# Delta rule: the second value head's tokens are scaled by ScalarE instead of VectorE, and the next head's key products stand ahead of the third output projection

## The chip, the cores and the metric

One core of a Trainium2 chip runs the whole program. The metric is the device time of one execution in microseconds (us), given as the median of three runs.

## The reference, cut to what matters

The program is one decoder layer: a gated delta rule, a cross attention with quantised operands, and a feed-forward part with a 2-of-4 selection. Only the delta rule is touched. x is 4 x 256 x 256 (batch, tokens, width), there are 16 key heads, and each has two value heads; a head is 128 wide.

```python
qkvz = (hidden_states @ W_qkvz).reshape(Bb, Ss, NUM_K, 2 * DK + 2 * RATIO * DV)
...
mixed = jax.nn.silu(jnp.transpose(conv, (0, 2, 1)))      # 4 taps along the tokens, on q, k and v
...
q = _l2norm(q) * DK ** (-0.5)
k = _l2norm(k)
def step(state, inp):
    qt, kt, vt, gt, bt = inp
    state = state * jnp.exp(gt)[..., None, None]
    pred = jnp.einsum('bhk,bhkv->bhv', kt, state)
    delta = (vt - pred) * bt[..., None]
    state = state + kt[..., None] * delta[..., None, :]
    out = jnp.einsum('bhk,bhkv->bhv', qt, state)
    return (state, out)
...
core = core * jax.lax.rsqrt(var + EPS) * norm_weight * jax.nn.silu(z)
return core.reshape(Bb, Ss, VAL_DIM) @ W_out
```

The kernel doesn't normalise the keys; it multiplies the values by the key's length (`nk`, one number per token and batch) and puts the rest into other factors. That multiplication is what the change moves.

## The kernel before

The delta rule is worked in chunks of 128 tokens (two chunks c, 0 and 1), all four batches b side by side. The outer loop goes over the 16 key heads n ("rounds"). A round does two things at once on every engine: the solve, state and output of head n, and the preparation (projections, convolution, token turns) of head m = n + 1. The body of a round is written out by hand for each engine, with pieces of both streams in an interleaved order, and `each_head` calls it: heads 0 and 1 are written out, heads 2 to 13 are six passes of a loop whose body holds two heads, and heads 14 and 15 are written out. So the instruction stream jumps back five times, after heads 3, 5, 7, 9 and 11.

TensorE's products for the preparation go to two PSUM banks, `pj0` and `pj1`, used strictly in turn; the list `ROUND_USES` fixes who has which turn. A new use waits on `pj_free` until the reader of the use before has emptied the bank. In that list the four value-token turns `vt00, vt01, vt10, vt11` end a round (value head, chunk), and `k0, k1` begin the next one: `vt10` and `k0` share `pj0`, `vt11` and `k1` share `pj1`. `v_tokens` (L480 to L486) makes a value-token turn on TensorE: four 128 x 128 transposes. `keep_v` (L952 to L957) empties it on VectorE: one 128 x 512 multiplication by `nk` into `Vt`. `piece` (L439 to L449) makes one half of a projection; tile 0 is the keys (`k0`, `k1`), tile 1 the queries.

The output of a head goes out by four calls of `project_out` (L601 to L613), one for each chunk and value head. I call them out1 to out4: (0,0), (0,1), (1,0), (1,1). Each writes two PSUM banks `ob0` and `ob1`, two batches each, and `add_x` (L1045 to L1056) on VectorE adds them to x, scaled by the row's `rr`. `project_out` waits on `out_free` until `add_x` of the call before has read the bank. `rr` comes from `rms`, half on VectorE (L1026, L1029) and a square root on ScalarE (L813).

At the end of a round the engines have, in order:

- TensorE: the turns `vt10` and `vt11`, out3 of head n; and in the next round's body `k0`, `k1`, then out4 of head n, then the query products, then `first_t` (L502), with which the next head's solve begins.
- VectorE: `rms` for the groups of chunk 1, `add_x` for out2, `keep_v` twice (`vt10`, `vt11`), `add_x` for out3; next round: two taps of the key convolution (L929), `add_x` for out4, the third tap.
- ScalarE: `keep_yT` (L817) for the two groups of chunk 1, `rms` (L813) for the same; next round: `keep_raw` (L754, L755), which copies `k0` and `k1` out of PSUM for the convolution.

SyncE loads the next but one head's weights (`wk`, L379) as soon as the last gate product of a round has been made.

Of the kernel before, what the change touches and what calls it, by code (L numbers as in the profile page):

```python
# [20 lines left out]
NC = S // P  # L21
# [206 lines left out]
def phase_delta_rule(nc, sem, x_sb, xnT, consts, G_all, B_all, EG_all, lane_dram, dram):  # L228


    with ExitStack() as ctx:
# [200 lines left out]
        def _(pe):  # L432
# [47 lines left out]
            def v_tokens(m, h, c):  # L480
                ps, full = fill(m, f"vt{h}{c}")
                pe.wait_ge(silu_done, 4 * m + 3 + h)
                vT = conv[2 + h][:].rearrange("p b s -> p (b s)")
                for b in range(B):
                    last = nc.tensor.transpose(v3(ps)[:, b, :], vT[:, toks(c, b)], ident)
                last.then_inc(full, 1)  # L486
# [146 lines left out]
            for h in range(HV):  # L633
                for c in range(NC):
                    v_tokens(0, h, c)

            def body(n, j, par, stage, stage2):
                m, mp = n + 1, 1 - par
                mj = j + 1 if par else j
                if stage:  # L640
                    piece(m, mj, mp, 0, 0)
                    piece(m, mj, mp, 0, 1)
                if not (isinstance(n, int) and n == 0):
                    project_out(n - 1, j, 1 - par, 1, 1)
                if stage:
                    piece(m, mj, mp, 1, 0)
                    piece(m, mj, mp, 1, 1)
                for g in range(NG):
                    first_t(n, g)
                gates_z(n, par, 0)  # L650
                for g in range(NG):
                    level_x(n, par, g, 4)
                if stage:
                    kq_tokens(m, mp, "kt", 0)
                    kq_tokens(m, mp, "kt", 1)
                for g in range(NG):
                    level_tw(n, g, 4)
                if stage:
                    segment_sums(m, 0)
                    segment_sums(m, 1)  # L660
                    products(m, mp, "KK", 0)
                    products(m, mp, "KK", 1)
                    segment_sums(m, 2)
                    segment_sums(m, 3)
                for g in range(NG):
                    level_x(n, par, g, 5)
                    turn_t(n, g, 5)
                if stage:
                    piece(m, mj, mp, 2, 0)
                    piece(m, mj, mp, 2, 1)  # L670
                for g in range(NG):
                    level_tw(n, g, 5)
                gates_z(n, par, 1)
                for g in range(NG):
                    turn_t(n, g, 6)
                    level_x(n, par, g, 6)
                gates_z(n, par, 2)
                for g in range(HV):
                    level_tw(n, g, 6)
                if stage:  # L680
                    piece(m, mj, mp, 3, 0)
                for g in range(HV):
                    solve(n, par, g)
                for g in range(HV, NG):
                    level_tw(n, g, 6)
                if stage:
                    piece(m, mj, mp, 3, 1)
                for g in range(HV):
                    outputs(n, g)
                if stage:  # L690
                    kq_tokens(m, mp, "qt", 0)
                    kq_tokens(m, mp, "qt", 1)
                for g in range(HV):
                    state(n, par, g)
                if stage:
                    products(m, mp, "QK", 0)
                    products(m, mp, "QK", 1)
                for g in range(HV, NG):
                    from_state(n, par, g, kT)
                gates_z(n, par, 3)  # L700
                for g in range(HV, NG):
                    from_state(n, par, g, qT)
                for g in range(HV, NG):
                    solve(n, par, g)
                for g in range(HV):
                    turn(n, g)
                if stage:
                    v_tokens(m, 0, 0)
                for g in range(HV, NG):
                    outputs(n, g)  # L710
                project_out(n, j, par, 0, 0)
                if stage:
                    v_tokens(m, 0, 1)
                for g in range(HV, NG):
                    turn(n, g)
                project_out(n, j, par, 0, 1)
                if stage:
                    v_tokens(m, 1, 0)
                    v_tokens(m, 1, 1)
                project_out(n, j, par, 1, 0)  # L720
                if not stage:
                    project_out(n, j, par, 1, 1)
# [3 lines left out]
        def _(act):  # L726
# [41 lines left out]
            def silu(m, par, tile):  # L768
                act.wait_ge(conv_step, 12 * m + 3 * (tile + 1))
                flat = conv[tile][:].rearrange("p b s -> p (b s)")  # L770
                out = (kT[par][:], qT[par][:], flat, flat)[tile]
                nc.scalar.activation(out, flat, ACT.Silu).then_inc(silu_done, 1)
# [42 lines left out]
            def keep_yT(n, g):  # L815
                act.wait_ge(g_full[g], n * G_STEPS[g // HV] + YT_STEP[g // HV])
                nc.scalar.activation(YT[g][:], v3(bank[g]), ACT.Copy, scale=normw[:, 0:1]).then_inc(yT_ready[g], 1)  # L817

            def decays(m, par, g):
                ps, free = full(m, f"E{g}")  # L820
                reach(act, y_ready[g], m - 1)
                last = nc.scalar.activation(E[par][g][:], v3(ps), ACT.Exp)
                if g < HV:
                    last = nc.scalar.activation(last_e[par][g][:], v3(ps)[:, :, P - 1], ACT.Exp)
                last.then_inc(free, 1)
# [26 lines left out]
                keep(0, "QK", c, QK)  # L852
            for tile in range(2, 4):
                silu(0, 0, tile)

            def body(n, j, par, stage, stage2):
                m, mp = n + 1, 1 - par
# [51 lines left out]
                    keep_yT(n, g)  # L909
                for g in range(HV, NG):  # L910
                    rms(n, g)
            each_head(act, body)

        @block.vector
        def _(dve):
# [115 lines left out]
            def right_side(n, par, g):  # L1031

                h = g % HV
                dve.wait_ge(g_full[g], n * G_STEPS[1] + KS_STEP)
                nc.vector.tensor_tensor(R[g][:], v3(bank[g]), per_b(egk[par], 1, h), ALU.mult).then_inc(r_ready[g], 1)
                dve.wait_ge(r_ready[g], 2 * n + 1)
                nc.vector.tensor_tensor(R[g][:], Vt[par][:, h, 1], R[g][:], ALU.subtract).then_inc(r_ready[g], 1)
# [28 lines left out]
            convolve(0, 0, 2)  # L1066
            convolve(0, 0, 3)
            q_numbers(0, 0)
            for h in range(HV):
                for c in range(NC):  # L1070
                    keep_v(0, 0, h, c)

            def body(n, j, par, stage, stage2):
                m, mp = n + 1, 1 - par
# [69 lines left out]
                for g in range(HV, NG):  # L1144
                    rms(n, par, g)
                add_x(n, 0, 1)
                if stage:
                    keep_v(m, mp, 1, 0)
                    keep_v(m, mp, 1, 1)
                add_x(n, 1, 0)  # L1150
                if not stage:
                    add_x(n, 1, 1)
# [1195 lines left out]
```

## Time and profile before

| | |
|---|---|
| median of 3 runs | 2904.11 us (2903.82 to 2907.34) |
| the profiled execution | 2916.45 us |
| its span, first to last instruction | 2914.7 us |
| busy share of the span: PE, DVE, ACT, POOL | 87%, 77%, 65%, 22% |
| mean granted TensorE clock | 0.952 |
| from 100 to 1370 us (heads 0 to 15): PE busy | 1190.33 of 1270 us |

PE, DVE, ACT, POOL and SP are the engines TensorE, VectorE, ScalarE, GpSimd and SyncE; PEld is TensorE's loading of weights. A row of the timeline gives start, length, engine, source line, operation, output <- input, shapes and how many instructions were merged; in brackets stands how long the engine idled before it and what it waited for. "issue" is idle time in which the engine waited for nothing that the profile shows. A float32 product counts as two matmul instructions, so x8 are four products.

### The profile page before, as it was taken

The page shows a single profiled execution, that of the slowest core. Times are in us where ns is not written, and L with a number is a line of the kernel's source. Part 1 is how long each engine was busy: PE and PEld are TensorE (multiplying, and loading weights), DVE is VectorE, ACT ScalarE, POOL GpSimd, SP SyncE. Part 2 cuts the span into 40 slices and gives each one's busy share as a digit, 9 for nine tenths or more (in the row PEclk, how much of TensorE's full clock was granted, in tenths as well). Part 3 has the DMA queues.
Part 4 walks back from the last instruction along what each step waited for, and adds up shares of the span by engine and source line. Part 5 has one row for each costly group of instructions (what it writes and reads, how often), then busy time and mean ns, then how long its engine had stood idle before and what let it go on. Part 6 is the DMA issues. An engine that isn't in the chain of part 4 may idle for free. (4 is left out here: it accounts for less than half of the span.)

```text
span 2914.7 us, 63654 instructions
## 1 busy us (share of the span) xinstructions
PE 2529.9 (87%) x21550; PEld 1698.4 (58%) x21550; DVE 2253.8 (77%) x4558; ACT 1899.2 (65%) x4303; POOL 639.2 (22%) x963
## 2 busy tenths in 40 slices
PE   4899999999999999997883789989898989899777
PEld 3677777787777777786442344444444444444444
DVE  4577776666666776774996899989898989899756
ACT  3555545565555545552562699989898989899822
POOL 1444444433334444430660000000000000000000
PEclk7999999999999999998996899999999999999889
DMA  2000011010010011101330799999999999999810
GB/s 49 15 21 23 22 23 23 20 23 20 12 23 21 22 23 23 23 9 33 95 100 17 145 198 190 194 193 194 181 195 178 197 182 198 183 200 200 176 46 13
DMA packets 931984, 269.67 MB, mean 93 GB/s; under 512 B 885300, under 2 KB 924984, under 8 KB 930872
## 3 DMA queue, kind: packets, MB, share of 16 engines
q1 hardware_dynamic: 931640, 265.20, 46.2%
q8 instruction: 202, 3.31, 0.5%
q14 instruction: 142, 1.16, 0.1%
HBM read 43.72 MB, written 15.08 MB: 20 GB/s over the span
## 5 line engine op out<-in xcount | busy, mean ns | idle before, releaser
L1954 DVE TENSOR_REDUCE gmax<-a_ps 128x1 f32<-128x512 f32 (+1 forms) x1664 | 1003.4, 662 | 82.6 <-PE a_ps L1851 81.0
L1929 ACT ACTIVATE prob<-e_ps,bias,a_sq 128x1024 int16<-128x1024 f32 (+1 forms) x896 | 982.2, 1097 | 95.4 <-PE e_ps L1861 94.3
L1851 PE MATMUL a_ps<-K,Q 128*128 128x512 bf16 (+1 forms) x1664 | 571.7, 382 | 18.3 <-DMA a_sq<-sq_all 14.8
L1861 PE MATMUL e_ps<-K,Q 128*128 128x512 bf16 (+1 forms) x1664 | 510.3, 383 | 83.0 <-ACT prob L1929 46.5
L929 DVE SCALAR_TENSOR_TENSOR conv<-raw,cw,conv 128x1024 f32<-128x1024 f32 x192 | 255.7, 1333 | 94.2 <-ACT conv L755 92.3
L1861 PEld LDWEIGHTS e_ps<-K,Q 128*128 128x128 bf16 x1664 | 136.6, 98 | 289.6 <-ACT prob L1929 201.7
L1877 PEld LDWEIGHTS o_ps<-V,pT 128*128 128x128 f16 (+1 forms) x6528 | 228.4, 96 | 127.0 <-issue 44.7
L1877 PE MATMUL o_ps<-V,pT 128*128 128x16 bf16 (+1 forms) x6528 | 233.0, 170 | 40.4 <-DMA pT<-prob 39.8
L447 PE MATMUL pj<-xnT,wk 128*128 128x512 f32 x512 | 247.1, 624 | 23.1 <-issue 12.1
L1851 PEld LDWEIGHTS a_ps<-K,Q 128*128 128x128 bf16 x1664 | 153.6, 98 | 170.9 <-DVE gmax L1954 46.1
L754 ACT COPY raw<-pj 128x512 f32<-128x512 f32 x128 | 74.8, 584 | 247.2 <-PE pj L447 247.2
L1233 POOL TENSOR_TENSOR R<-T,last_e 128x512 f32<-128x512 f32 x32 | 32.6, 1039 | 671.4 <-DVE T L991 671.4
L447 PEld LDWEIGHTS pj<-xnT,wk 128*128 128x128 f32 x512 | 97.1, 198 | 123.3 <-issue 105.6
L1929 ACT ACTIVATION_READ_ACCUMULATOR prob<-e_ps,bias,a_sq 128x1 f32 x896 | 167.7, 187 | 0.0
L458 PE MATMUL pj<-wk,xnT 128*128 128x256 f32 x512 | 125.3, 388 | 0.0
L1225 POOL TENSOR_TENSOR lane_w<-lane_w,lane_t 128x15 f32<-128x15 f32 (+7 forms) x240 | 104.1, 434 | 38.1 <-DVE T L991 20.5
L1218 POOL TENSOR_TENSOR lane_t<-lane_w,lane_n 128x15 f32<-128x15 f32 (+7 forms) x240 | 100.8, 420 | 36.7 <-DMA lane_n<-lane_n_dram 17.8
L1053 DVE SCALAR_TENSOR_TENSOR x_sb<-ob,rr,x_sb 128x256 f32<-128x256 f32 x256 | 106.0, 475 | 2.9 <-PE ob L610 2.8
L765 ACT ACTIVATE sz<-pj 128x512 f32<-128x512 f32 x64 | 38.0, 593 | 103.6 <-PE pj L458 103.6
L458 PEld LDWEIGHTS pj<-wk,xnT 128*128 128x128 f32 x512 | 92.9, 191 | 11.9
L967 DVE TENSOR_SCALAR X<-bank 128x128 f32<-128x128 f32 x64 | 18.7, 292 | 98.9 <-PE bank L518 98.9
L1534 PE MATMUL kv_ps<-wkv,cxT 128*128 128x512 f32 (+1 forms) x204 | 93.5, 601 | 0.4 <-DVE Vf L1624 0.4
(251 smaller groups left out, 4592.4 us busy)
## 6 DMA issues: line engine op xcount, KB each, us to landing
wk<-in_L_attn_W_qkvz SPq DMA_DIRECT2D x16, 768.0 KB, 4.4
K<-k_parts SPq DMA_DIRECT2D x16, 600.4 KB, 6.9
k_parts<-k3T SPq DMA_DIRECT2D x25, 384.0 KB, 4.3
cx<-in_ctx SPq DMA_DIRECT2D x25, 256.0 KB, 4.2
pT<-prob SPq DMA_TRANSPOSE x384, 4.0
wo<-in_L_attn_W_out SPq DMA_DIRECT2D x16, 256.0 KB, 2.9
lane_n_dram<-NT SPq DMA_DIRECT2D x256, 8.0 KB, 1.5
V<-Vq SPq DMA_DIRECT2D x16, 204.0 KB, 7.4
```

The lines of the kernel that those rows point to most:

```text
L447: last = nc.tensor.matmul(ps[:], wk[par][:, k, col:col + P], xnT[:, k, hf * 512:(hf + 1) * 512], start=(k == 0), stop=(k == KD - 1))
L458: last = nc.tensor.matmul(ps[:, b * HV * P:(b + 1) * HV * P], xnT[:, k, toks(c, b0 + b)], wk[par][:, k, 2 * P + HV * P:WCOLS], start=(k == ...
L929: nc.vector.scalar_tensor_tensor(conv[tile][:], raw[tile % 2][:, :, tap:tap + S], cw[par][:, tile, tap:tap + 1], conv[tile][:], ALU.mult, ...
L1053: last = nc.vector.scalar_tensor_tensor(rows, ob[b // 2][:, b % 2, :], rr[g][:, b:b + 1], rows, ALU.mult, ALU.add)
L1218: nc.gpsimd.tensor_tensor(product, lane_w[:, 0:r, j:j + 1].broadcast_to([P, r, t]), lane_n[:, j:j + 1, r:SUB].broadcast_to([P, r, t]), ALU ...
L1225: last = nc.gpsimd.tensor_tensor(lane_w[:, 0:r, r:SUB], lane_w[:, 0:r, r:SUB], product, ALU.subtract)
L1534: last = nc.tensor.matmul(kv_ps[c][0:rows, :], cxT[i % 2][c][:, kk, 0:rows], wkv[:, kk, :], start=(kk == 0), stop=(kk == KD - 1))
L1851: nc.tensor.matmul(a_ps[(i % UNITS + k) % ARING][:, 0:ga(k).stop - ga(k).start], Q[hp][:, t * P:(t + 1) * P], K[hp][:, ga(k)], start=True, ...
L1861: last = nc.tensor.matmul(e_ps[(i + k) % 2][:, s - lo:e - lo], Q[hp][:, t * P:(t + 1) * P], K[hp][:, s:e], start=True, stop=True)
L1877: last = nc.tensor.matmul(o_ps[:, 0:HD], pT[parity(i)][0:keys, c, :].bitcast(F16), V[hp][0:keys, c, :], start=(c == 0), stop=(c == CH - 1))
L1929: nc.scalar.activation(prob[parity(i)][:, ge(k)], e_ps[(i + k) % 2][:, 0:ge(k).stop - ge(k).start], ACT.Exp, bias=bias[parity(i)][:, 0:1], ...
L1954: nc.vector.tensor_reduce(gmax[parity(i)][:, k:k + 1], a_ps[(i % UNITS + k) % ARING][:, 0:ga(k).stop - ga(k).start], AX_X, ALU.max).then_i ...
```

## The change

Three edits. The scaling of `vt10` and `vt11` goes from VectorE to ScalarE, where one instruction can scale by only one number per partition, so that a turn takes four instructions, one per batch; they stand at the end of ScalarE's round, behind `rms`. The products `k0` and `k1` go from the start of a round's body on TensorE to the end of the body before, ahead of out3. VectorE's `right_side`, which reads `Vt`, gets a wait for ScalarE's part of it.

```diff
@@ TensorE @@
+            piece(1, 0, 1, 0, 0)
+            piece(1, 0, 1, 0, 1)
 
             def body(n, j, par, stage, stage2):
...
-                if stage:
-                    piece(m, mj, mp, 0, 0)
-                    piece(m, mj, mp, 0, 1)
...
                     v_tokens(m, 1, 0)
                     v_tokens(m, 1, 1)
+                if stage2:
+                    piece(n + 2, j + 1, par, 0, 0)
+                    piece(n + 2, j + 1, par, 0, 1)
                 project_out(n, j, par, 1, 0)
@@ ScalarE @@
+            def keep_v(m, par, h, c):
+                ps, free = full(m, f"vt{h}{c}")
+                act.wait_ge(nk_ready, m + 1)
+                for b in range(B):
+                    last = nc.scalar.activation(Vt[par][:, h, c, b, :], v3(ps)[:, b, :], ACT.Copy, scale=nk[:, c, b:b + 1])
+                last.then_inc(free, 1)
...
+            for c in range(NC):
+                keep_v(0, 0, 1, c)
...
                 for g in range(HV, NG):
                     rms(n, g)
+                if stage:
+                    keep_v(m, mp, 1, 0)
+                    keep_v(m, mp, 1, 1)
@@ VectorE @@
             def right_side(n, par, g):
+                kept(n, f"vt{h}1")
...
-            for h in range(HV):
-                for c in range(NC):
-                    keep_v(0, 0, h, c)
+            for c in range(NC):
+                keep_v(0, 0, 0, c)
...
                 add_x(n, 0, 1)
-                if stage:
-                    keep_v(m, mp, 1, 0)
-                    keep_v(m, mp, 1, 1)
                 add_x(n, 1, 0)
```

On TensorE, at the end of the second head of the loop's body, the four rows of `k0` and `k1` (L447) come in front of out3 (L610):

```order
 L485 MATMUL pj<-consts,conv 128x128 [waits silu_done,pj_free1]
 L485 MATMUL pj<-consts,conv 128x128 x3
+L65 ISA
+L447 MATMUL pj<-xnT,wk 128x512 [waits wk_in1,pj_free0]
+L447 MATMUL pj<-xnT,wk 128x512
+L447 MATMUL pj<-xnT,wk 128x512 [waits pj_free1]
+L447 MATMUL pj<-xnT,wk 128x512
 L65 ISA [waits yT_ready2]
 L610 MATMUL ob<-wo,YT 128x256 [waits out_free]
```

The turns `vt10` and `vt11` (L485) are now followed by `k0`, whose wait `pj_free0` is given by the reader of `vt10`. In the same place a little later, around the loop's jump (L360), they are gone:

```order
 L360 REGISTER_ALU
 L360 COMPARE_AND_BRANCH
-L447 MATMUL pj<-xnT,wk 128x512 [waits wk_in1,pj_free0]
-L447 MATMUL pj<-xnT,wk 128x512
-L447 MATMUL pj<-xnT,wk 128x512 [waits pj_free1]
-L447 MATMUL pj<-xnT,wk 128x512
 L610 MATMUL ob<-wo,YT 128x256 [waits out_free,yT_ready3]
 L610 MATMUL ob<-wo,YT 128x256
```

Nothing but the jump is left between out3 and out4 on TensorE. On ScalarE, the end of the loop's body before, from the two `keep_yT` to the first copy of the next round:

```order
L817 ACTIVATE YT<-bank,normw 128x512 [waits g_full2]
L817 ACTIVATE YT<-bank,normw 128x512 [waits g_full3]
L813 ACTIVATE rr<-rr 128x4 [waits rr_step2]
L813 ACTIVATE rr<-rr 128x4 [waits rr_step3]
L360 REGISTER_ALU
L360 COMPARE_AND_BRANCH
```

And the same place after (line numbers are two higher there):

```order
L819 ACTIVATE YT<-bank,normw 128x512 [waits g_full3]
L815 ACTIVATE rr<-rr 128x4 [waits rr_step2]
L815 ACTIVATE rr<-rr 128x4 [waits rr_step3]
L731 REGISTER_ALU
L825 ACTIVATE Vt<-pj,nk 128x128 [waits nk_ready,pj_full0]
L825 ACTIVATE Vt<-pj,nk 128x128 x3
L825 ACTIVATE Vt<-pj,nk 128x128 [waits nk_ready,pj_full1]
L825 ACTIVATE Vt<-pj,nk 128x128 x3
L360 REGISTER_ALU
L360 COMPARE_AND_BRANCH
```

The eight scalings stand behind both square roots of `rms`, which wait for VectorE's `rr_step`.

## Rows read from the trace of the kernel before

**Rows 1.** Waits, 100 to 1370 us: who waited for whom, total, times, longest.

```profile
PE ob L610 <- DVE x_sb L1053: 29.6, 22, 1.9
PE pj L447 <- issue: 12.1, 5, 2.8
```

**Rows 2.** Timeline of PE, end of head 6 (no jump): vt10/vt11, out3, k0/k1, out4, first_t.

```profile
655.16 1.04 PE L485 MATMUL pj<-consts,conv 128*128 128x128 f32 x8
658.07 1.99 PE L610 MATMUL ob<-wo,YT 128*128 128x256 f32 x8 [1.87 <-DVE x_sb L1053]
659.90 3.60 PE L447 MATMUL pj<-xnT,wk 128*128 128x512 f32 x8
663.34 1.89 PE L610 MATMUL ob<-wo,YT 128*128 128x256 f32 x8
...
668.50 1.91 PE L502 MATMUL bank<-consts,W 128*128 128x128 f32 x16
```

**Rows 3.** Timeline of PE, ends of heads 5 and 7 (with the jump).

```profile
574.27 2.94 PE L610 MATMUL ob<-wo,YT 128*128 128x256 f32 x8 [1.88 <-DVE x_sb L1053]
578.74 5.30 PE L447 MATMUL pj<-xnT,wk 128*128 128x512 f32 x8 [1.53 <-issue]
...
737.55 2.40 PE L610 MATMUL ob<-wo,YT 128*128 128x256 f32 x8 [1.89 <-DVE x_sb L1053]
742.28 5.44 PE L447 MATMUL pj<-xnT,wk 128*128 128x512 f32 x8 [2.34 <-issue]
...
752.73 1.91 PE L502 MATMUL bank<-consts,W 128*128 128x128 f32 x16
```

**Rows 4.** Windows: length; busy PE, PEld, DVE, ACT, POOL; granted PE clock, DMA, GB/s.

```profile
100.00:1370.00 1270.00, 1190.33 (x9840) 978.03 (x9838) 867.78 (x1705) 679.62 (x1924) 510.36 (x824) 0.99 0.09 19
...
742.30:745.60 3.30, 3.30 (x4) 1.49 (x5) 0.00 (x0) 0.00 (x0) 2.13 (x5) 0.50 0.02 5
493.20:496.50 3.30, 3.30 (x8) 2.67 (x9) 2.71 (x6) 0.00 (x0) 3.14 (x4) 0.51 0.00 0
```

**Rows 5.** Timeline of DVE and ACT, end of head 6.

```profile
657.14 1.66 DVE L1053 SCALAR_TENSOR_TENSOR x_sb<-ob,rr,x_sb 128x256 f32<-128x256 f32 x4
657.22 0.20 ACT L813 ACTIVATE rr<-rr 128x4 f32<-128x4 f32 x1 [1.13 <-DVE rr L1029]
...
658.72 1.28 DVE L957 TENSOR_TENSOR Vt<-pj,nk 128x512 f32<-128x512 f32 x2
...
664.74 2.61 DVE L929 SCALAR_TENSOR_TENSOR conv<-raw,cw,conv 128x1024 f32<-128x1024 f32 x2 [3.18 <-ACT conv L755]
```

**Rows 6.** Tile attT (after attention), ns min/median/max; then one pair in the timeline.

```profile
L2080 ACT ACTIVATE attT<-at_ps,sv_col x16: 359/364/368, 2765.7 to 2778.1; 128x128 f32<-128x128 f32 x16
2765.72 0.62 ACT L2080 ACTIVATE attT<-at_ps,sv_col 128x128 f32<-128x128 f32 x2 [7.57 <-PE at_ps L2054]
```

**Rows 7.** Timeline of PE and DVE, end of head 15: out3, its add_x, out4.

```profile
1359.77 1.97 PE L610 MATMUL ob<-wo,YT 128*128 128x256 f32 x8 [0.28 <-DVE x_sb L1053]
1360.98 1.67 DVE L1053 SCALAR_TENSOR_TENSOR x_sb<-ob,rr,x_sb 128x256 f32<-128x256 f32 x4 [0.57 <-PE ob L610]
1362.00 1.97 PE L610 MATMUL ob<-wo,YT 128*128 128x256 f32 x8 [0.27 <-DVE x_sb L1053]
```

**Rows 8.** Timeline of POOL across the jump after head 7.

```profile
728.92 4.93 POOL L1169 TENSOR_TENSOR gm<-consts,gk 128x512 f32<-128x512 f32 x4
733.82 1.27 POOL L1183 TENSOR_TENSOR AT<-E,consts 128x512 f32<-128x512 f32 x1
```

**Rows 9.** Timeline of PE, end of head 14: out3 and out4.

```profile
1307.55 1.97 PE L610 MATMUL ob<-wo,YT 128*128 128x256 f32 x8 [1.10 <-DVE x_sb L1053]
1310.31 1.97 PE L610 MATMUL ob<-wo,YT 128*128 128x256 f32 x8 [0.80 <-DVE x_sb L1053]
```

**Rows 10.** SP's issue of the weights in head 6; all issues, KB, us to landing.

```profile
640.98 0.40 SPq L379 DMA_DIRECT2D wk<-in_L_attn_W_qkvz  x1
wk<-in_L_attn_W_qkvz SPq DMA_DIRECT2D x16, 768.0 KB, 4.4
```

## Prediction

> **What bounds the kernel now.** I read the page's busy shares first, then the waits of the stretch that holds the sixteen heads, then the timeline of TensorE at the ends of heads, since only these are touched. In that stretch TensorE is busy for 1190 of 1270 us [rows 4], so a head costs what TensorE's work costs plus its few holes. In the waits [rows 1] the reader is to see two of these holes: the output projections wait for VectorE's add_x (29.6 us in 22 cases), and the key products wait five times for nothing that the profile shows (12.1 us). The timeline tells where they lie. At an ordinary end of a head [rows 2] TensorE finishes the turns vt10 and vt11 at 656.2, is idle for 1.87 us until add_x of out2 has emptied its bank, and then runs out3, k0 and k1, out4 and the query products without a gap; first_t begins 10.43 us after out3 did (668.50 - 658.07). Where the loop jumps back [rows 3] a second hole lies between out3 and k0: 2.34 us after head 7, 1.53 us after head 5, 12.1 us over the five jumps. Behind it k0 and k1 take 5.44 us instead of 3.60 us. The windows say why [rows 4]: the granted clock is 0.50 there (the 1.2 GHz level), against a mean of 0.99 over all heads (the 2.4 GHz level, with short falls). So after a jump first_t comes 15.18 us after out3's start (752.73 - 737.55), 4.75 us more than without. The clock can also fall after the 1.87 us hole alone: at 493.20 it is 0.51 through all of out3, with no jump near [rows 4], and out3 took 2.94 and 2.40 us instead of 1.99 us after heads 5 and 7 [rows 3]. That makes three ends out of the fourteen at which k0 and k1 are moved (heads 0 to 13: five with a jump, nine without).
>
> **The change, part by part. The scalings on ScalarE.** VectorE loses 1.28 us a head [rows 5], but it did them while TensorE was in out3, so this time was hidden and nothing is won by it. What matters is when the banks come free, because k0 now stands behind them. ScalarE reaches the scalings after the last rms, which it starts at 657.22 [rows 5], so it begins them at about 657.35. The same operation on the same shape, 128 x 128 from PSUM with a scale per partition, is in the trace: 0.364 us each, and 0.62 us for two, so 0.26 us from one to the next [rows 6]. Four take 3 x 0.26 + 0.364 = 1.14 us: vt10 is free at 658.5, vt11 at 659.5. TensorE starts some 0.08 us after a release (add_x's second of four ends near 657.99, out3 starts at 658.07 [rows 2, 5]), so k0 starts at about 658.57, which is 0.5 us later than out3 did. The hole that k0 was put into is not filled: it grows from 1.87 to 2.4 us, because the release on which it ends now comes from ScalarE behind rms. I bound this at 0 (a turn in VectorE's 0.64 us [rows 5]) to +0.8 us (one more handover such as the 0.28 us of [rows 7]) and keep the value of the same operation.
>
> The Trainium skill, page "ScalarE: Activation LUTs", section "What ACT_TABLE_LOAD costs", gives an ACTIVATE 186 ns plus 0.833 ns an element, 93 ns for each pointer operand, and an overlap of 93 ns. By that one scaling would be 0.386 us and four 1.27 us (an estimate from that page), and the sum below would be 14 x 0.13 = 1.8 us higher; the trace's 0.364 us decides.
>
> **Key products ahead of out3.** The same instructions in another order, but k0 and k1 stood between out3 and out4 and covered add_x of out3, which must empty a bank before out4 may write it. Now out4 follows out3 at once. The end of head 15 shows that already [rows 7]: add_x starts 1.21 us after out3, out4 2.23 us after it, where 1.72 us would do without a wait (668.50 - 663.34 less 3.44 for two halves of a projection [rows 2]). That is +0.5 us. The sum for an ordinary end: 0.5 + 0.5 = +1.0 us (bounds 0.5 to 1.3), nine times, +9.0 us. A hole of 2.4 us in place of 1.87 us will also let the clock fall more often. A fall costs 1.7 us (3.68 us for out3 at 493, from its window's 0.51, against 1.99 us), and it met three ends in fourteen; I take one or two more among the nine, +2 us (bounds 0 to 4).
>
> **At the five jumps** the order helps. In front of the jump there are now k0, k1 and out3, 5.2 us of TensorE's work with no wait in it after vt11 is free, where there was out3 alone. Whether this work hides the jump depends on when its time starts. Two rows say that it doesn't start when the engine has run dry. After head 5 out3 ran slow, 2.94 us, and the hole shrank to 1.53 us; after head 7 it took 2.40 us and the hole was 2.34 us: k0 started 4.47 and 4.73 us after out3 began in both cases [rows 3]. And POOL crosses the same jump without any hole, under four gm operations of 4.93 us in all [rows 8]. If the time to k0 counts from the last wait before the jump (out3's second bank, about 0.75 us after its start), it is some 4 us; after the change it counts from vt11's release at 1.5 us past the old start of out3, so out4 can start at about 5.5 to 6 us, and by then out3 hasn't been cleared by add_x anyway (0.5 + 3.55 + 2.15 = 6.2 us). The jump is then hidden, the end costs what an ordinary one does (+1.0 us), and 4.75 - 1.0 = 3.7 us are won, less about 0.7 us for the falls of the clock that the first hole still brings: 3.0 us, five times, -15 us (bounds 0.1 to 3.9 us each). VectorE's own jump, so far hidden under its wait for the keys (3.18 us even at an ordinary end [rows 5]), stays hidden if it is no longer than TensorE's.
>
> The Trainium skill, page "Perfetto Trace Analysis", section "Sequencer Loop", says that the sequencer pushes engine instructions into a queue, where they wait, and deals with control instructions itself. By that alone the jump would have been hidden before as well; the holes of rows 3 say that it was not. That the hole got shorter behind the slower out3 fits the rule.
>
> **The rest.** At the end of head 14 no key products move, but VectorE's scalings no longer stand in front of add_x of out3: out4 comes 2.23 us after out3 instead of 2.76 us [rows 7, 9], -0.5 us. Before head 0 ScalarE needs 2.2 us for two turns where VectorE needed 1.3 us; TensorE has the query products and a load ahead of it there, 0 to +1 us, taken as 0. The weights for k0 are issued at 640.98 and land in 4.4 us [rows 10], 13 us before k0 now needs them: nothing. The extra wait in right_side is long satisfied when it is reached: nothing.
>
> **Sum:** +9.0 + 2.0 - 15.0 - 0.5 = -4.5 us on the profiled execution's 2916.45 us (span 2914.7 us and 1.75 us around it), so 2912 us there. That execution lies 12.3 us above the median of the runs shown; nothing in the change depends on the difference, so I put the sum on the median: 2899.6, say 2900 us.
>
> **The rivals.** *The jump stays open.* The jump's time counts from the last instruction done, not from the last wait; then out4 begins 2.4 us after out3 ends, the clock falls for out4 and the query products, and a jump wins only 0.1 us. The sum is +9 + 2 - 0.5 - 0.5 = +10 us, 2914 us: slower. It decides as soon as a jump's hole stays above 1.7 us, for then five jumps give back less than the 9 us of the ordinary ends. For it speaks that k0's 5.44 us had an idle engine in front; against it rows 3 and 8. Chance 0.2. *The clock stays up.* With 5.2 us of dense work between the two holes it falls at no jump, and no more often at ordinary ends; with the ordinary ends at 0.8 us this is +7.2 - 5 x 3.7 - 0.5 = -12 us, 2892 us. For it speaks that eleven of fourteen ends keep it now; against it that the first hole grows. Chance 0.12. *The two halves cancel for a different reason:* a jump on VectorE or ScalarE, hidden until now, comes out behind out3's add_x and eats half of what TensorE's jump frees, 1.5 us each: -4.5 + 7.5 = +3 us, 2907 us. Chance 0.13. The forecast keeps 0.55.
>
> **How the numbers follow.** No change can be told below 0.2%, 5.8 us. Around the forecast the bounds of its terms spread it by some 5 us either way, so of its 0.55 about 0.21 is faster by more than that, 0.33 within, 0.01 slower. The open jump adds 0.16 slower and 0.04 within, the steady clock 0.12 faster, the cancelling 0.11 within and 0.02 slower. Faster 0.33, same 0.48, slower 0.19. The range from 2890 to 2913 us takes in all cases but the tails of the open jump and of the steady clock; the forecast's own range is 2894 to 2906 us.
>
> **What would show it.** At an ordinary end the new profile should have k0 starting some 2.4 us after vt11, released by ScalarE's Vt; out4 2.2 us after out3, released by add_x; first_t 11.4 us after the time at which add_x of out2 frees its bank. At the five jumps the wait marked issue should be gone from k0 and be under 1 us, if anything, before out4. The forecast is wrong if k0 starts at once behind vt11 (then it is faster by far), or if the issue waits still add up to 10 us, now before out4.

## The result, and the profile after

The changed kernel takes 2917.81 us (median of 18 runs, 2911.25 to 2925.69); the kernel before, run beside it, 2908.6 us (18 runs, 2903.82 to 2923.56, a little above the 2904.11 us of the first three). The ratio is 1.003, with a 95% interval from 1.0017 to 1.0042: slower by 0.3%, some 9 us. The forecast was 2900 us and faster by 0.15%; the time lies above its range and the sign is wrong.

What the change does is done in the sixteen heads. I measure them from head 0's turn vt10 to the end of the last add_x, in the one profiled execution of each kernel; the first two rows are of the kernel before, the others of the changed one (start, length, engine, line, operation, tiles).

```profile
167.70 1.04 PE L485 MATMUL pj<-consts,conv 128*128 128x128 f32 x8
1363.21 1.67 DVE L1053 SCALAR_TENSOR_TENSOR x_sb<-ob,rr,x_sb 128x256 f32<-128x256 f32 x4 [0.56 <-PE ob L610]
```

```profile
168.49 1.04 PE L485 MATMUL pj<-consts,conv 128*128 128x128 f32 x8
1371.62 1.67 DVE L1068 SCALAR_TENSOR_TENSOR x_sb<-ob,rr,x_sb 128x256 f32<-128x256 f32 x4 [0.56 <-PE ob L610]
```

That is 1197.2 us before (1363.21 + 1.67 - 167.70) and 1204.8 us after: +7.6 us. The profiled executions as wholes differ by only 1.5 us (2916.45 and 2917.95 us), mainly because what comes behind the heads, which the change doesn't touch, took 1549.8 us before and 1542.9 us after. I call the first figure the head time below; it covers the same heads on the same data in every kernel here, and leaves out the attention behind them, whose own time moves from kernel to kernel (last section). It comes from one execution of each kernel, the medians from many.

The waits from 100 to 1380 us of the changed kernel answer to [rows 1]:

```profile
PE pj L447 <- ACT Vt L825: 33.2, 14, 2.4
PE ob L610 <- DVE x_sb L1068: 3.4, 11, 1.1
```

The five waits for nothing ahead of the keys are gone, and so are nearly all the waits of the output projections. In their place all fourteen moved key products wait for ScalarE's scalings, 33.2 us. TensorE at the end of head 6, beside [rows 2]:

```profile
658.74 1.04 PE L485 MATMUL pj<-consts,conv 128*128 128x128 f32 x8
662.21 5.25 PE L447 MATMUL pj<-xnT,wk 128*128 128x512 f32 x8 [2.43 <-ACT Vt L825]
667.29 3.99 PE L610 MATMUL ob<-wo,YT 128*128 128x256 f32 x16
671.12 3.60 PE L447 MATMUL pj<-xnT,wk 128*128 128x512 f32 x8
674.55 1.91 PE L502 MATMUL bank<-consts,W 128*128 128x128 f32 x16
```

The hole is 2.43 us, as forecast. But k0 and k1 behind it take 5.25 us where they took 3.60. From vt10 to first_t are 15.81 us (674.55 - 658.74) against 13.34 us in [rows 2] (668.50 - 655.16): +2.47 us. The end of head 7, with the jump, beside [rows 3], and head 0:

```profile
740.69 1.04 PE L485 MATMUL pj<-consts,conv 128*128 128x128 f32 x8
744.09 5.27 PE L447 MATMUL pj<-xnT,wk 128*128 128x512 f32 x8 [2.36 <-ACT Vt L825]
749.20 3.99 PE L610 MATMUL ob<-wo,YT 128*128 128x256 f32 x16
...
756.46 1.91 PE L502 MATMUL bank<-consts,W 128*128 128x128 f32 x16
```

```profile
171.78 3.70 PE L447 MATMUL pj<-xnT,wk 128*128 128x512 f32 x8 [2.25 <-ACT Vt L825]
```

At head 7 out3 and out4 stand in one row of sixteen instructions: the jump between them leaves no hole. This end looks like the one of head 6 in every respect, the slow key products included. Head 0 is the only end of the fourteen where k0 and k1 keep their 3.70 us. The windows (columns as in [rows 4]) over the head time, before and then after, and of the changed kernel over k0 at the end of head 6 and over out3 and out4 behind it:

```profile
167.70:1364.88 1197.18, 1124.91 (x9257) 921.76 (x9255) 822.54 (x1616) 641.18 (x1810) 475.34 (x770) 0.99 0.09 19
168.49:1373.29 1204.80, 1136.37 (x9257) 923.61 (x9255) 805.32 (x1586) 672.77 (x1930) 469.13 (x770) 0.98 0.09 19
662.30:665.60 3.30, 3.30 (x5) 1.44 (x6) 0.08 (x1) 0.81 (x4) 3.22 (x3) 0.54 0.02 5
667.30:671.00 3.70, 3.59 (x17) 2.77 (x16) 2.64 (x5) 1.18 (x2) 1.31 (x4) 1.00 0.00 0
```

The granted clock is 0.54 in k0 and k1, near the 1.2 GHz level, and back at 2.4 GHz in out3. With the same 9257 instructions TensorE is busy for 11.5 us more than before, and idle for 3.8 us less: it isn't waiting more, it is running slower.

ScalarE's side, end of head 6: add_x, the last rms and the eight scalings.

```profile
660.72 1.66 DVE L1068 SCALAR_TENSOR_TENSOR x_sb<-ob,rr,x_sb 128x256 f32<-128x256 f32 x4
660.79 0.20 ACT L815 ACTIVATE rr<-rr 128x4 f32<-128x4 f32 x1 [1.13 <-DVE rr L1043]
660.94 2.17 ACT L825 ACTIVATE Vt<-pj,nk 128x128 f32<-128x128 f32 x8
```

The scalings begin only after ScalarE has idled for 1.13 us, because they stand behind a square root that waits for VectorE.

### The profile page after: what moved, and what is told of

Same layout as the page of the kernel before. It is cut to its first block and busy times, and to the rows that moved or that the text cites. A ratio compares the mean times of both kernels' runs of the same rounds, so it can differ in the third digit from the quotient of the medians.

```text
span 2916.2 us, 63641 instructions
## 1 busy us (share of the span) xinstructions
PE 2522.9 (87%) x21359; PEld 1700.5 (58%) x21550; DVE 2237.5 (77%) x4526; ACT 1932.5 (66%) x4431; POOL 633.6 (22%) x963
## 5 line engine op out<-in xcount | busy, mean ns | idle before, releaser
L1872 PE MATMUL e_ps<-K,Q 128*128 128x512 bf16 (+1 forms) x1601 | 496.3, 383 | 99.9 <-ACT prob L1940 49.7
L1862 PE MATMUL a_ps<-K,Q 128*128 128x512 bf16 (+1 forms) x1536 | 522.8, 382 | 15.9 <-DMA a_sq<-sq_all 14.5
L447 PE MATMUL pj<-xnT,wk 128*128 128x512 f32 x512 | 260.1, 651 | 44.5 <-ACT Vt L825 33.6
L447 PEld LDWEIGHTS pj<-xnT,wk 128*128 128x128 f32 x512 | 101.4, 209 | 151.6 <-issue 113.0
```

Of the source, the lines that this page charges most:

```text
L447: last = nc.tensor.matmul(ps[:], wk[par][:, k, col:col + P], xnT[:, k, hf * 512:(hf + 1) * 512], start=(k == 0), stop=(k == KD - 1))
L1862: nc.tensor.matmul(a_ps[(i % UNITS + k) % ARING][:, 0:ga(k).stop - ga(k).start], Q[hp][:, t * P:(t + 1) * P], K[hp][:, ga(k)], start=True, ...
L1872: last = nc.tensor.matmul(e_ps[(i + k) % 2][:, s - lo:e - lo], Q[hp][:, t * P:(t + 1) * P], K[hp][:, s:e], start=True, stop=True)
```

## The experiments

Time and ratio are against the kernel before, run beside it; the head time is from one profile each. A key product counts as slow when k0 and k1 together take over 5 us.

| | median us | before | ratio, 95% interval | head time, against before | slow k0/k1 of 14 |
|---|---|---|---|---|---|
| changed kernel | 2917.81 | 2908.6 | 1.003 [1.0017, 1.0042] | +7.6 | 13 |
| e1 | 2879.14 | 2910.72 | 0.989 [0.9865, 0.9915] | -27.5 | 0 |
| e2 | 2881.3 | 2910.72 | 0.9908 [0.9885, 0.9931] | -12.5 | 0 |
| e3 | 2909.13 | 2910.72 | 0.9992 [0.9976, 1.0008] | +0.6 | 5, as before |
| e4 | 2936.23 | 2910.72 | 1.0095 [1.0072, 1.0118] | +28.4 | 14 |
| e5 | 2875.47 | 2912.24 | 0.9864 [0.9845, 0.9882] | -35.7 | 0 |
| e6 | 2878.38 | 2912.24 | 0.9887 [0.9868, 0.9907] | -23.9 | 0 |
| e7 | 2913.06 | 2912.24 | 1.0005 [0.9986, 1.0025] | +9.2 | 12 |
| e8 | 2867.52 | 2912.24 | 0.9836 [0.9816, 0.9856] | -38.5 | 0 |
| e9 | 2916.29 | 2906.59 | 1.0035 [1.0017, 1.0053] | +1.5 | 9 |
| e10 | 2907.21 | 2906.59 | 0.9993 [0.9975, 1.001] | -14.9 | 0 |

**e1: the scalings ahead of the square roots.** From the changed kernel:

```diff
@@ ScalarE @@
-                for g in range(HV, NG):
-                    rms(n, g)
                 if stage:
                     keep_v(m, mp, 1, 0)
                     keep_v(m, mp, 1, 1)
+                for g in range(HV, NG):
+                    rms(n, g)
```

> The changed kernel with ScalarE's eight scalings moved ahead of its two square roots of rms (chunk 1), right behind keep_yT. Theory A: vt10 comes free about 1.1 us after its turn, the hole in front of k0 shrinks from 2.4 to about 1.0 us, the clock stays up, so an end of a head costs about 0.6 us less than in the kernel before and one with a jump 5.3 us less: 9 x 0.6 + 5 x 5.3 + 0.5 + some 2 for clock falls of before = 34 us below the kernel before, about 2875 us. Theory B: only k0's start moves, by 1.4 us at fourteen ends: 20 us below the changed kernel, about 2898 us, with k0 and k1 still at 5.25 us.

Measured 2879.14 us, near theory A's 2875 and far from theory B's 2898. The key products at the end of head 6, and out4 at two of the ends with a jump:

```profile
645.42 3.70 PE L447 MATMUL pj<-xnT,wk 128*128 128x512 f32 x8 [0.87 <-ACT Vt L825]
```

```profile
572.11 1.99 PE L610 MATMUL ob<-wo,YT 128*128 128x256 f32 x8 [1.71 <-DVE x_sb L1068]
...
889.34 1.99 PE L610 MATMUL ob<-wo,YT 128*128 128x256 f32 x8 [2.07 <-issue]
```

The hole is 0.79 to 0.87 us, and k0 and k1 take 3.70 us, at all fourteen ends. One exchange of neighbours turns the change from 0.3% slower to 1.1% faster. What theory A didn't have is that out4 now meets the jump: it waits 1.71 to 2.07 us after heads 3, 5, 9 and 11. The rows put this down to VectorE's add_x, or to nothing, but the trace also has the jump's own rows. They are the compare and branch of L360, on the sequencers that feed TensorE (PEldq) and VectorE (DVEq): count, ns shortest/median/longest, first to last start. First the five jumps, then the one after head 5 and add_x of out3 there:

```profile
L360 PEldq COMPARE_BRANCH  x5: 3361/4837/5085, 407.8 to 1043.5; - x5
L360 DVEq COMPARE_BRANCH  x5: 56/56/67, 411.2 to 1047.0; - x5
```

```profile
L360 PEldq COMPARE_BRANCH  x1: 4725/4725/4725, 567.1 to 567.1; - x1
569.58 1.74 DVE L1068 SCALAR_TENSOR_TENSOR x_sb<-ob,rr,x_sb 128x256 f32<-128x256 f32 x4 [2.79 <-PE ob L610]
```

TensorE's branch takes 4.7 to 5.1 us at those four ends, and 3.36 us after head 7, where out4 waits only 0.18 us; VectorE's takes 0.06 us. At head 5 TensorE's ends at 571.8, and out4 starts at 572.11, though add_x of out3 was over at 571.3. So the hole is the jump's own, on TensorE, and not VectorE's.

**e2: the hole filled with idle work.** Hole and clock change together in e1. Here k0 is released as in the changed kernel; the last turn before it is only made five times over, so that TensorE isn't idle.

```diff
@@ v_tokens @@
-                for b in range(B):
-                    last = nc.tensor.transpose(v3(ps)[:, b, :], vT[:, toks(c, b)], ident)
+                for again in range(5 if h == 1 and c == 1 else 1):
+                    for b in range(B):
+                        last = nc.tensor.transpose(v3(ps)[:, b, :], vT[:, toks(c, b)], ident)
```

> The changed kernel, with the turn vt11 made five times over instead of once (the same transposes into the same bank, 16 more matmuls of about 0.11 us, 1.74 us), so that TensorE works through most of its 2.4 us hole while k0 still starts when ScalarE has emptied vt10. Theory A (the changed kernel is slow because the longer hole lets TensorE's clock fall at nearly every end of a head): the hole shrinks to about 0.7 us, k0 starts where it did, k0 and k1 take 3.55 us instead of 5.25 us at most of the fourteen ends, and the time falls by 13 x 1.7 = 22 us, to about 2896 us where the changed kernel has 2918. Theory B (the late start of k0 and the lost cover of add_x cost the time, the clock only accompanies them): k0 and k1 may be quicker, but the time stays within 5 us of the changed kernel's.

Measured 2881.3 us. The end of head 6, then out3 and out4 around the jump after head 5:

```profile
647.00 2.78 PE L486 MATMUL pj<-consts,conv 128*128 128x128 f32 x24
650.48 3.69 PE L447 MATMUL pj<-xnT,wk 128*128 128x512 f32 x8 [0.70 <-ACT Vt L826]
```

```profile
573.61 3.99 PE L611 MATMUL ob<-wo,YT 128*128 128x256 f32 x16
```

k0 starts 3.48 us after vt10 does (650.48 - 647.00), as in the changed kernel (662.21 - 658.74 = 3.47), so nothing was released earlier; sixteen useless transposes more, and k0 and k1 take 3.69 us. The head time is 20.2 us shorter than the changed kernel's, 1.55 us for each of its thirteen falls. This shows the clock as the cost, apart from the late start of k0, and the 20.2 us are theory A's 22. The median fell by more (29 us below before, where the heads give 12.5), which the heads don't account for.

**e3 and e4: each half of the change alone.** e3 has ScalarE's scalings, and the keys behind out3 as before; e4 moves the keys, and leaves the scalings on VectorE behind add_x.

```diff
@@ e3, TensorE (from the changed kernel) @@
-            piece(1, 0, 1, 0, 0)
-            piece(1, 0, 1, 0, 1)
...
+                if stage:
+                    piece(m, mj, mp, 0, 0)
+                    piece(m, mj, mp, 0, 1)
...
-                if stage2:
-                    piece(n + 2, j + 1, par, 0, 0)
-                    piece(n + 2, j + 1, par, 0, 1)
                 project_out(n, j, par, 1, 0)
@@ e4, VectorE (from the changed kernel; ScalarE's keep_v and the wait in right_side are out) @@
...
                 add_x(n, 0, 1)
+                if stage:
+                    keep_v(m, mp, 1, 0)
+                    keep_v(m, mp, 1, 1)
                 add_x(n, 1, 0)
```

> ScalarE's part of the change alone: the scalings of vt10 and vt11 on ScalarE behind rms, the key products behind out3 as before. Theory A: nothing waits for the scalings, since out3 lies between them and k0; the hole is 1.87 us and the jumps' holes are back, so the time is that of the kernel before within 3 us (0.5 us less for head 14). Theory B says the same. Rival C (the scaling on ScalarE is itself the cost, for it takes 2.2 us where VectorE took 1.3): slower than the kernel before by 9 us, like the whole change.

> TensorE's part of the change alone: k0 and k1 ahead of out3, the scalings on VectorE behind add_x of out2 as before. VectorE frees vt10 at 0.64 us into its two scalings, so k0 starts 1.4 us later than out3 did and the hole is 3.2 us. Theory A: the clock falls at every end; an ordinary end costs 1.4 + 0.4 + 1.7 = 3.5 us more than before, one with a jump 4.75 - 3.5 = 1.2 us less: 9 x 3.5 - 5 x 1.2 = +25 us on the kernel before, about 2934 us. Theory B (no part for the clock): 9 x 1.8 - 5 x 2.9 = +2 us, about 2911 us.

Measured 2909.13 us for e3, no change to be told from before; 2936.23 us for e4. In e4, at the end of head 6:

```profile
671.69 5.39 PE L447 MATMUL pj<-xnT,wk 128*128 128x512 f32 x8 [3.34 <-DVE Vt L959]
```

The scalings on ScalarE cost nothing by themselves and gain nothing, so rival C is out. Moving the keys alone makes holes of 3.15 to 3.34 us and fourteen falls, and the time is that of theory A (2934 us), not of B (2911 us). The two halves belong together, and together they still leave 2.4 us.

**e5: the first half of the query product between the jump and out4.** On e1:

```diff
@@ TensorE @@
+                if stage:
+                    piece(m, mj, mp, 1, 0)
                 project_out(n, j, par, 1, 1)
                 if stage:
-                    piece(m, mj, mp, 1, 0)
                     piece(m, mj, mp, 1, 1)
```

> The changed kernel with ScalarE's scalings ahead of its square roots (as in e1), and the first half of the query product moved ahead of out4 in the next round. After heads 3, 5, 9 and 11, e1 has 1.7 to 2.1 us of idle TensorE ahead of out4, and 0.2 to 0.4 us at the others. Theory J (the jump itself holds TensorE, whatever instruction comes first behind it): the idle time only moves ahead of the query product; 10 x 0.3 us are won at the other ends, about 2876 us, and the jumps' holes of 1.7 to 2.1 us remain. Theory V (out4 waits for VectorE's add_x, which is late behind VectorE's own jump): the query product's 1.7 us cover it, 4 x 1.8 us more are won, about 2869 us, and the holes are gone.

Measured 2875.47 us; head time 8.2 us below e1's. The query products behind the jumps after heads 3 and 5:

```profile
408.87 1.98 PE L447 MATMUL pj<-xnT,wk 128*128 128x512 f32 x4 [0.29 <-issue]
...
567.76 1.98 PE L447 MATMUL pj<-xnT,wk 128*128 128x512 f32 x4 [1.76 <-issue]
```

After heads 3, 9 and 11 the hole shrinks to 0.29, 0.35 and 0.53 us, after head 5 it stays at 1.76 us. Neither theory explains this. Theory V fails in its cause, since e1's rows already show VectorE's jump at 0.06 us and add_x done before. Theory J is right that the jump holds TensorE whatever comes behind it, but the jump itself was shorter here:

```profile
L360 PEldq COMPARE_BRANCH  x5: 3311/3627/4882, 405.1 to 1036.1; - x5
```

It takes 4.88 us after head 5, as at four ends of e1, and 3.3 to 3.8 us at the other four. No run tells whether e5's order makes it shorter or whether it varies by itself.

**e6 and e7: no jumps.** The kernel before, and the changed kernel, with the loop written out:

```diff
@@ each_head, both @@
-            for n in range(2):
-                body(n, 0, n, True, True)
-            with engine.Fori(1, NK // 2 - 1) as j:
-                for par in range(2):
-                    body(2 * j + par, j, par, True, True)
-            j = NK // 2 - 1
-            body(2 * j, j, 0, True, False)
-            body(2 * j + 1, j, 1, False, False)
+            for n in range(NK):
+                body(n, n // 2, n % 2, n < NK - 1, n < NK - 2)
```

> The kernel before with all sixteen heads written out, so that no jump is left; nothing else differs. Theory P (a jump in the kernel before costs its hole and the fallen clock behind it, 4.75 us by the rows of before): 5 x 4.75 = 24 us less, about 2886 us. Rival Q (the hole takes the place of another wait of that end, or the time is lost again within the head): under 5 us less, 2905 us or more.

> The changed kernel with all sixteen heads written out, so that no jump is left; nothing else differs. Theory H (the changed order hides the jumps on TensorE, and what makes the kernel slower is the 2.4 us hole ahead of k0 and the clock that falls behind it): within 3 us of the changed kernel, 2914 to 2921 us, and k0 and k1 still take about 5.3 us at thirteen ends. Rival (a part of each jump is still paid, in a place where the profile shows another engine's wait): 5 x 2 = 10 us less, about 2907 us.

e6 measured 2878.38 us, its head time 23.9 us below before: the 24 us of theory P. The median fell by 10 us more, in what comes behind the heads (last section). The end of head 7 in e6, where [rows 3] had the jump:

```profile
725.24 1.97 PE L604 MATMUL ob<-wo,YT 128*128 128x256 f32 x8 [1.86 <-DVE x_sb L1047]
727.04 3.60 PE L441 MATMUL pj<-xnT,wk 128*128 128x512 f32 x8
```

The first hole is still there, at every end, and the clock stays up at all fourteen. A jump of the kernel before costs its hole and the slow products behind it: from vt10 to first_t the five ends took 89.9 us before and take 66.5 us in e6, 4.7 us less each. The fall at head 4, which has no jump, is gone too. The Trainium skill, page "Runtime: NRT & Kernel Launch", section "Instruction fetch mechanics", says that a taken branch whose target isn't among the two pages of instructions at hand stalls the engine until that page is fetched, and that this is one reason why kernels prefer full unrolling. The price here agrees with the advice; the fetch itself no row here shows.

e7 measured 2913.06 us, with runs from 2902.93 to 2929.71 us, which by itself decides for neither theory. Its head time speaks for H: 1206.4 us against the changed kernel's 1204.8. Without jumps nothing is won in the heads, and the holes and slow keys are there as before, apart from two of the fourteen ends, after heads 3 and 8, that kept the clock. Heads 3, 4 and 8:

```profile
417.91 3.70 PE L441 MATMUL pj<-xnT,wk 128*128 128x512 f32 x8 [2.25 <-ACT Vt L819]
...
498.38 5.40 PE L441 MATMUL pj<-xnT,wk 128*128 128x512 f32 x8 [2.25 <-ACT Vt L819]
...
827.46 3.70 PE L441 MATMUL pj<-xnT,wk 128*128 128x512 f32 x8 [2.50 <-ACT Vt L819]
```

Head 8 kept it behind the longest hole of this run, 2.50 us.

So the jump was hidden by the change, as forecast. The slow clock isn't what hides it: e2 and e10 have fast keys and the same five jumps, and out3 and out4 follow each other there without a hole (the row of sixteen in e2 above). In e1 the jump shows because it took longer there, 4.7 to 5.1 us against 3.3 to 3.7 us in e2, and began later, 2.1 us after k0 against 1.2 us.

**e8: early scalings, the query product ahead of out4, no jumps.** e5 with the loop written out as in e6.

> All three together: the early scalings, the query product ahead of out4, no jumps. The time of e5 less what its jumps still cost: by theory J of e5 about 4 x 1.9 us less than e5, by theory V the same as e5; about 2868 us by both, and it is then the fastest of all. No hole above 1 us on TensorE at any end of a head, and k0 and k1 at 3.7 us everywhere. If the clock falls all the same, 1.7 us more per end at which it does.

Measured 2867.52 us, 1.6% below the kernel before and the fastest of all; the end of head 7:

```profile
721.34 3.70 PE L441 MATMUL pj<-xnT,wk 128*128 128x512 f32 x8 [0.79 <-ACT Vt L820]
```

At each of the fourteen ends 0.79 or 0.80 us are left of a hole, and from k0 to first_t nothing else waits. The head time is only 2.8 us below e5's: the jumps cost e5 little, in the execution that was profiled.

**e9 and e10: how much of the hole must be filled.** e2 with the turn made twice, and three times.

```diff
@@ v_tokens (from e2) @@
-                for again in range(5 if h == 1 and c == 1 else 1):
+                for again in range(2 if h == 1 and c == 1 else 1):    # e10: 3
```

> The changed kernel, with the turn vt11 made twice instead of once (the second time for nothing), so that the hole ahead of k0 shrinks from about 2.3 to about 1.9 us, the length that it has in the kernel before, while k0 starts at the same time and nothing else moves. Theory L (how long TensorE stands still there decides whether the clock falls, whatever comes behind the hole): as before, at three ends or fewer out of fourteen, so 10 to 13 x 1.7 us less than the changed kernel, 2896 to 2900 us. Rival M (the order does it: the dense k0 and k1 right behind the hole bring the clock down, where out3 did not): still twelve or thirteen falls, 2915 to 2920 us.

> The same with vt11 made three times: a hole of about 1.4 us. Theory L: no fall or one, about 2895 us. Rival M: as with two turns, falls at most ends, 2915 to 2920 us, although five turns (a hole of 0.5 to 0.7 us) had none.

e9 measured 2916.29 us, and neither theory foresaw its profile. The key products at the ends of heads 3 to 6, then two windows of them (heads 4 and 5):

```profile
408.12 3.70 PE L447 MATMUL pj<-xnT,wk 128*128 128x512 f32 x8 [1.94 <-ACT Vt L826]
...
489.73 3.69 PE L447 MATMUL pj<-xnT,wk 128*128 128x512 f32 x8 [2.02 <-ACT Vt L826]
...
569.88 5.40 PE L447 MATMUL pj<-xnT,wk 128*128 128x512 f32 x8 [1.95 <-ACT Vt L826]
...
651.79 5.39 PE L447 MATMUL pj<-xnT,wk 128*128 128x512 f32 x8 [2.02 <-ACT Vt L826]
```

```profile
489.80:493.10 3.30, 3.30 (x8) 1.55 (x9) 0.10 (x1) 1.96 (x6) 3.22 (x3) 1.00 0.02 5
570.00:573.30 3.30, 3.30 (x5) 1.26 (x6) 0.12 (x1) 0.86 (x4) 3.22 (x3) 0.52 0.04 7
```

Five ends keep the clock, behind holes of 1.83 to 2.02 us, then all nine others lose it, behind holes of 1.94 to 2.02 us. That speaks against M in its plain form (five ends kept it with the keys behind the hole) and against L in its plain form (length alone doesn't decide). In this run every end loses the clock once one has lost it; in e7 it was not so. In e10 the hole is 1.39 to 1.58 us and no end loses it:

```profile
571.30 3.70 PE L447 MATMUL pj<-xnT,wk 128*128 128x512 f32 x8 [1.50 <-ACT Vt L826]
```

Its head time is 14.9 us below before, 22.5 us below the changed kernel, as L has it, and M, which expected falls at most ends, is out for a hole of this length. Its median, 2907.21 us, isn't what L expected: the attention gave the gain back (last section). Whether a hole of 2.4 us with out3 behind it, and not the keys, would lose the clock as often, no run tests.

## Why the prediction was wrong

**The step that failed** is the clock term at ordinary ends: "I take one or two more among the nine, +2 us (bounds 0 to 4)", and with it the "about 0.7 us" a jump. Measured were thirteen falls at fourteen ends, eight of the nine ordinary ones and all five with a jump. A fall costs 1.55 to 1.7 us (e2 and e7), as the prediction took from the rows (1.7 us); the number of them was wrong. I had counted three ends in fourteen behind 1.87 us and raised that a little for a hole of 2.4 us. A count doesn't scale with a hole's length like that: in the traces here no hole up to 1.58 us lost the clock in front of moved keys, holes of 1.94 to 2.02 us did so at 9 ends in e9, and holes of 2.24 us or more at nearly all (13, 12 and 14 ends of 14 in the changed kernel, e7 and e4). These are counts, in which one fall often follows another, and not a limit: e7's head 8 kept the clock behind 2.50 us. The largest price of the change lay in a term that the prediction bounded at 4 us. That the falls are the cost is shown by e2, which leaves k0 where it was and takes them away; why they come at nearly every end stays open.

**Ordinary ends.** Forecast +1.0 us each without the clock: measured +0.9 us at head 0, the one end that kept it. The parts came out a little otherwise, at the end of head 6 beside [rows 2]: k0 starts 0.56 us later after vt10 than out3 did (forecast 0.5), and out3 with out4 behind it costs 0.28 us (forecast 0.5; from 667.29 to 671.12 are 3.83 us, against 1.83 + 1.72 us). With a fall an end is 2.47 us longer. Against nine ends at +1.0 us and 2 us for the clock, 11 us, the nine cost some 19 us: seven at 2.47, head 0 at 0.9, and head 4 at 0.8, which had its fall before already [rows 4].

**The jumps.** Hidden, as forecast, and the wait marked issue went [rows 1]. From vt10 to first_t the five ends took 89.9 us before and 78.9 us after: -11.0 us, forecast -15. The difference is again the fall: 1.55 to 1.7 us a jump against the 0.7 us taken. The mechanism was right: the jump's time counts from the last wait in front of it, not from the last instruction done. After head 7 of the kernel before, the branch begins on TensorE's sequencer at 738.4, 0.9 us after out3, and after head 5 of the changed kernel at 581.5, 1.2 us after k0 and with out3 still to come. On VectorE and ScalarE it takes 0.04 to 0.07 us, so the rival with a jump that was hidden there had no ground.

```profile
L360 PEldq COMPARE_BRANCH  x1: 3575/3575/3575, 738.4 to 738.4; - x1
```

```profile
L360 PEldq COMPARE_BRANCH  x1: 3949/3949/3949, 581.5 to 581.5; - x1
```

**ScalarE.** The hole was forecast at 2.4 us and is 2.25 to 2.44 us; four scalings were put at 1.14 us, and the first four take that:

```profile
660.94 1.14 ACT L825 ACTIVATE Vt<-pj,nk 128x128 f32<-128x128 f32 x4
```

The Trainium skill's formula for them, on the page "ScalarE: Activation LUTs", section "What ACT_TABLE_LOAD costs", gave four 1.27 us (an estimate from that page), so the rows of the same operation were the better source. That the release was late because of the order behind rms was seen, priced at 0.5 us a head, and not followed further; e1 shows what it was worth.

**Head 14** gained its 0.5 us: out4 starts 2.23 us after out3, against 2.76 us in [rows 9].

```profile
1316.49 1.96 PE L610 MATMUL ob<-wo,YT 128*128 128x256 f32 x8 [1.10 <-DVE x_sb L1068]
1318.72 1.97 PE L610 MATMUL ob<-wo,YT 128*128 128x256 f32 x8 [0.27 <-DVE x_sb L1068]
```

**The sum** with the falls as they came: 19 - 11 - 0.5 = +7.5 us, measured +7.6 us in the heads. Of the rivals, the one that forecast slower (the jump stays open, 2914 us) came nearest in time and was wrong in its cause; none had the clock fall at nearly every end.

## What to carry to other kernels

When a change lengthens an idle stretch of TensorE, price it twice: the stretch itself, and the slow products behind it, at the fallen clock, as if that came at every place where the stretch repeats; and test this by filling the stretch with idle work before arguing about the rest. When dense work is moved up behind a wait, first move its releaser up too: here one exchange on ScalarE was worth 1.4%. A loop's jump belongs where enough work that waits for nothing stands in front of it on TensorE, or the loop is written out. And read the sequencers' own rows: the length of the branch stands there, and with it whether a hole belongs to a jump, and on which engine.

## What the runs showed of the hardware

The falls of the clock come in runs. In the changed kernel they come at every end from head 1 on, in e9 at every end from head 5 on, in e6 (holes of 1.86 us, no jump) nowhere, though in the kernel before out3 was slowed at three ends behind the same 1.87 us. With the falls the ends of e9 follow each other every 81.8 to 82.0 us (651.79 - 569.88 = 81.91), without them, in e10, every 80.1 to 80.4 us. A run can end: in e7, where an end with a fall is followed by the next after 82.1 to 82.5 us, k0 and k1 take 5.40, 5.38 and 5.27 us at heads 0 to 2, 3.70 us at head 3, then 5.40, 5.40, 5.39 and 5.28 us, 3.70 us at head 8, and 5.33 to 5.40 us from head 9 on. Why a fall is so often followed by another, and what decides between ends with equal holes, no run here tells.

The loop's jump, when it is taken, is dear on TensorE alone. Its branch takes 3.3 to 3.7 us there in the kernel before and 3.5 to 4.7 us in the changed one, up to 5.1 us in e1, and 0.08 us the one time in each kernel that it isn't taken; on the other three engines it takes 0.04 to 0.07 us either way. The branch runs while products issued before it are still at work, so its time starts before TensorE runs dry: the first product behind it comes 4.5 to 4.8 us after out3's start in the kernel before ([rows 3] for two). Work in front of it that waits for nothing hides it, if there is enough.

The attention behind the heads, whose code is the same everywhere, took 1149 us in the profiled execution of before, 1126 us in that of e2 and 1163 us in that of e10 (from its first score product to the scaling of its output). The medians show it too: e2 gained 17 us more than its heads, e10 lost 15 us against them. All of it in e2 and in e10 (windows, columns as in [rows 4]):

```profile
1597.40:2723.80 1126.40, 1008.57 (x10242) 522.39 (x10242) 1047.15 (x2179) 1031.12 (x2049) 0.00 (x0) 0.98 0.99 193
```

```profile
1598.90:2761.80 1162.90, 1021.04 (x10242) 525.57 (x10242) 1048.14 (x2179) 1032.54 (x2050) 0.00 (x0) 0.95 1.00 187
```

The same instructions take longer where the mean granted clock is lower: 0.98 in e2, 0.95 in e10, 0.96 before, and 0.97 in the three kernels with the loop written out, where the attention took 1130 to 1133 us. What in the heads' timing sets this stays open; where a change is worth a few microseconds, it is as large as the change.
